# State-space segment sums: one fp32 matmul on two alternating spread tiles, in place of two fp32r matmuls on a split spread

### Which function is being tuned?

```python
dt = jax.nn.softplus(dt + dt_bias)
A = -jnp.exp(A_log)
dA = jnp.exp(dt * A)
...
def step(h, inp):
    x_t, B_t, C_t, dt_t, dA_t = inp
    h = h * dA_t[:, :, None, None] + (dt_t[:, :, None] * x_t)[..., None] * B_t[:, None, None, :]
    y = jnp.einsum('bhpn,bn->bhp', h, C_t)
    return (h, y)
...
y = ys.transpose(1, 0, 2, 3) + D_skip[None, None, :, None] * x
y = y.reshape(b, l, D_INNER)
y = y * jax.nn.silu(gate)
var = jnp.mean(y * y, axis=-1, keepdims=True)
y = y * jax.lax.rsqrt(var + EPS) * norm_w
return jnp.einsum('bld,do->blo', y, W_out)
```

### Which lines change?

The split of la is gone: la_hi, la_lo, the rounded copy of `beyond` and their semaphores. `spread` is now two fp32 tiles used in turn, part i in tile i % 2. GpSimd writes part i once the sum of part i-2 is done; the first two parts of a block are written by VectorE, both before the last convolution tile. A sum is one fp32 matmul.

```diff
-        beyond_r = sb("beyond_r", [P, P], F32R)
...
-        spread = [sb(f"spread_{n}", [P, PART, P], F32R) for n in ("hi", "lo")]
-        la_hi = sb("la_hi", [P, J, SSM_HEADS], F32R)
-        la_lo = sb("la_lo", [P, J, SSM_HEADS], F32R)
+        spread = [sb(f"spread{k}", [P, PART, P]) for k in range(2)]
...
-                            pool.wait_ge(seg_done, J * PARTS * b + i + PRIME)
-
-                            for dst, log in list(zip(spread, (la_hi, la_lo)))[q == 0:]:
-                                last = pool.tensor_tensor(
-                                    dst[:, :, :], upto[:, :].unsqueeze(1).to_broadcast([P, PART, P]),
-                                    log[:, q, p * PART:(p + 1) * PART].bitcast(F32).unsqueeze(2).to_broadcast(
-                                        [P, PART, P]), ALU.mult)
-                            last.then_inc(spread_made, 1)
+                            pool.wait_ge(seg_done, J * PARTS * b + i - 1 + PRIME)
+                            if i < 2:
+                                continue
+                            pool.tensor_tensor(
+                                spread[i % 2][:, :, :], upto[:, :].unsqueeze(1).to_broadcast([P, PART, P]),
+                                la[:, q, p * PART:(p + 1) * PART].unsqueeze(2).to_broadcast([P, PART, P]),
+                                ALU.mult).then_inc(spread_made, 1)
...
                     dve.tensor_scalar(la[:, :, :], la[:, :, :], -1.0, LOG_FLOOR, ALU.mult,
-                                      ALU.max).then_inc(la_capped, 1)
-                    dve.wait_ge(la_capped, b + 1)
-                    dve.tensor_copy(la_hi[:, :, :], la[:, :, :]).then_inc(la_hi_made, 1)
-                    dve.wait_ge(la_hi_made, b + 1)
-                    dve.tensor_tensor(la_lo[:, :, :], la[:, :, :], la_hi[:, :, :].bitcast(F32),
-                                      ALU.subtract).then_inc(la_made, 1)
-
-                def spread_high(b, p):
-
-                    if p:
-                        dve.wait_ge(seg_done, J * PARTS * b + p + PRIME)
-                    else:
-                        dve.wait_ge(la_made, b + 1)
+                                      ALU.max).then_inc(la_made, 1)
+
+                def spread_first(b, p):
+
+                    dve.wait_ge(la_made, b + 1)
+                    dve.wait_ge(seg_done, J * PARTS * b + PRIME)
                     dve.tensor_tensor(
-                        spread[0][:, :, :], upto[:, :].unsqueeze(1).to_broadcast([P, PART, P]),
-                        la_hi[:, 0, p * PART:(p + 1) * PART].bitcast(F32).unsqueeze(2).to_broadcast([P, PART, P]),
-                        ALU.mult).then_inc(high_spread, 1)
+                        spread[p][:, :, :], upto[:, :].unsqueeze(1).to_broadcast([P, PART, P]),
+                        la[:, 0, p * PART:(p + 1) * PART].unsqueeze(2).to_broadcast([P, PART, P]),
+                        ALU.mult).then_inc(first_spread, 1)
...
                     if q == 0:
-                        spread_high(b, 1)
...
-                    if q == 0:
-                        spread_high(b, 2)
-                        spread_high(b, 3)
...
                         if n == CONV_TILES - 1:
-                            spread_high(b, 0)
+                            spread_first(b, 0)
+                            spread_first(b, 1)
...
                 def segment(b, q, p):
                     i = PARTS * q + p
-                    pe.wait_ge(spread_made, J * PARTS * b + i + 1)
-                    if q == 0:
-                        pe.wait_ge(high_spread, PARTS * b + p + 1)
+                    if i < 2:
+                        pe.wait_ge(first_spread, 2 * b + i + 1)
+                    else:
+                        pe.wait_ge(spread_made, (J * PARTS - 2) * b + i - 1)
...
-                    pe.wait_ge(beyond_made, 1)
-                    for dst, start in zip(spread, (True, False)):
-                        last = pe.matmul(seg[(i + 1) % 2][:, :], beyond_r[:, :],
-                                         dst[:, :, :].rearrange("p h t -> p (h t)"), start=start, stop=not start)
-                    last.then_inc(seg_done, 1)
+                    pe.matmul(seg[(i + 1) % 2][:, :], beyond[:, :],
+                              spread[i % 2][:, :, :].rearrange("p h t -> p (h t)"),
+                              start=True, stop=True).then_inc(seg_done, 1)
```

More of the change, by code:

```diff
@@ L1311, in build_ssm @@
         dt_step = sem("dt_step")
-        la_capped = sem("la_capped")
-        la_hi_made = sem("la_hi_made")
         la_made = sem("la_made")
-        beyond_made = sem("beyond_made")
         sums_done = sem("sums_done")
@@ L1319, in build_ssm @@
         spread_made = sem("spread_made")
-        high_spread = sem("high_spread")
+        first_spread = sem("first_spread")
         seg_done = primed_sem("seg_done", "pe")
@@ L1810, in _ @@
                 dve.wait_ge(masks_made, 2)
-                dve.tensor_copy(beyond_r[:, :], beyond[:, :]).then_inc(beyond_made, 1)
                 with dve.Fori(0, BLOCKS) as b:
```

### Where does the old version spend its time?

One profiled execution on the slowest core, in us unless ns is written; L12 is line 12 of the kernel. 1 busy time (PEld: TensorE's weight loads), 2 busy tenths in 40 slices (PEclk: granted clock), 3 DMA queues, 4 the chain that ended last, 5 costly groups with the idle time before them and its releaser, 6 DMA issues. The chain is left out here.

```text
span 1985.0 us, 27776 instructions
## 1 busy us (share of the span) xinstructions
PE 1822.2 (92%) x9420; PEld 1196.6 (60%) x9420; DVE 1315.0 (66%) x1731; ACT 1017.8 (51%) x1369; POOL 468.9 (24%) x338
## 2 busy tenths in 40 slices
PE   6979999999999999799999768989888989799998
PEld 5743334334433443587888546766766767588886
DVE  6868886887788688345334478777778687443443
ACT  4568886886788688232222264354353543352221
POOL 5630000000000000142011246506417236361110
PEclk9989999999999999799999888998998989899999
DMA  2110001000100100331011230010010100331110
GB/s 94 36 43 1 1 2 43 1 1 2 43 1 2 64 1 1 130 109 57 13 63 64 78 109 1 28 37 11 21 32 11 53 0 21 122 112 64 64 43 22
DMA packets 36503, 79.38 MB, mean 40 GB/s; under 512 B 3376, under 2 KB 3504, under 8 KB 36272
## 3 DMA queue, kind: packets, MB, share of 16 engines
q1 hardware_dynamic: 36400, 78.00, 11.6%
HBM read 61.21 MB, written 16.78 MB: 39 GB/s over the span
## 5 line engine op out<-in xcount | busy, mean ns | idle before, releaser
L549 ACT ACTIVATE at_probs<-at_slot 128x1024 f32<-128x1024 f32 x512 | 496.6, 1029 | 128.7 <-PE at_slot L694 125.6
L694 PE MATMUL at_slot<-at_q_stack,k_stack 128*128 128x512 f32 x1024 | 318.5, 425 | 6.1 <-ACT at_probs L549 5.0
L694 PEld LDWEIGHTS at_slot<-at_q_stack,k_stack 128*128 128x128 f32 x1024 | 168.2, 188 | 245.0 <-ACT at_probs L549 184.9
L588 DVE TENSOR_TENSOR at_sums<-at_sums,at_probs 128x2048 f32<-128x2048 f32 x128 | 295.1, 2305 | 16.7 <-ACT at_probs L549 14.6
L1098 PE MATMUL f_gu_ps<-f_u_hi,f_gu_hi 128*128 128x512 f32 x704 | 281.6, 400 | 10.4 <-issue 7.2
L1098 PE MATMUL f_gu_ps<-f_u_lo,f_gu_hi 128*128 128x512 f32 x704 | 281.4, 400 | 0.0
L705 PE MATMUL at_pv<-at_probs,v_all 128*32 128x512 f32 x2048 | 272.7, 605 | 0.1
L588 DVE TENSOR_TENSOR at_sums<-at_probs 128x2048 f32<-128x2048 f32 x64 | 146.8, 2294 | 104.5 <-ACT at_probs L549 104.5
L1026 DVE SCALAR_TENSOR_TENSOR f_h<-f_gu_ps,f_scale,f_act_g 128x512 f32<-128x512 f32 x88 | 66.0, 750 | 215.2 <-ACT f_act_g L967 215.0
L967 ACT ACTIVATE f_act_g<-f_gu_ps,f_scale 128x512 f32<-128x512 f32 x88 | 60.6, 689 | 236.4 <-PE f_gu_ps L1098 236.4
L1098 PEld LDWEIGHTS f_gu_ps<-f_u_hi,f_gu_hi 128*128 128x128 f32 x704 | 134.4, 191 | 44.0 <-issue 9.2
(11 more groups left out here) (228 smaller groups left out, 3252.4 us busy)
## 6 DMA issues: line engine op xcount, KB each, us to landing
f_stage<-w_ffn SPq DMA_DIRECT2D x22, 512.0 KB, 3.8
f_stage<-w_ffn SPq DMA_DIRECT2D x22, 256.0 KB, 4.0
qkv_x<-x SPq DMA_DIRECT2D x16, 256.0 KB, 2.6
at_y<-x SPq DMA_DIRECT2D x4, 1024.0 KB, 5.5
x_next<-x_after_attention SPq DMA_DIRECT2D x4, 1024.0 KB, 7.9
f_y<-x_after_attention SPq DMA_DIRECT2D x4, 1024.0 KB, 5.6
x_next<-x_after_ffn SPq DMA_DIRECT2D x4, 1024.0 KB, 6.8
ss_res<-x_after_ffn SPq DMA_DIRECT2D x16, 256.0 KB, 2.6
```

Of the source, the lines that this page charges most:

```text
L549: act.activation(wide, slots[i % 3][:, :, :].rearrange("p h t -> p (h t)"), ACT.Exp, scale=SCALE).then_inc(exp_done, 1)
L588: dve.tensor_tensor(acc[:, :], first, probs[:, n % RING, :], ALU.add).then_inc(dve_added, 1)
L694: last = pe.matmul(slots[i % 3][:, h, :], k_stack[:, g, s * P:(s + 1) * P], q_stack[g % 2][:, 2 * half + h, :], start=True, stop=True)
```

### How long did it take before?

| | |
|---|---|
| median of 3 runs | 1989.6 us |
| the profiled execution | 1986.7 us, span 1985.0 us |
| TensorE busy | 1822.2 us (92%) |
| VectorE busy | 1315.0 us (66%) |
| ScalarE busy | 1017.8 us (51%) |
| GpSimd busy | 468.9 us (24%) |
| mean granted TensorE clock | 0.96 of full speed |

### What was expected?

TensorE was taken to bound the state-space stage. From 1989.6 us, -7 for later chunks, +4 for first chunks and -5 for half clock gave 1982; it said 1983 us, range 1968 to 2000 us.

### Faster or slower?

New time over old: 0.988, so faster.

The changed kernel takes 1964.65 us (median of 4 runs, 1963.75 to 1965.91) against 1988.61 us of the kernel before (4 runs, 1985.28 to 1992.13): 24 us less. The ratio is 0.988, 95% interval 0.9861 to 0.9899. That is faster, but more than was forecast, and outside of the range.

The account below looks back on a forecast made before the run.

Parts of the forecast that it names:

- half-clock stretches: TensorE matmuls of 0.63 us instead of 0.39 after idle gaps; shorter gaps should spare some: -5 us, perhaps -20 us.
- Chunk 0: The first chunk of each of the four blocks in the state-space stage: about +1 us each, +4 us in all.
- TensorE bounds the stage: State-space stage, 1285 to 1560 us of the profile: TensorE busy 247 of 275 us, so its work and idle time count.
- An fp32 sum: Each of 64 segment sums on TensorE: 0.93 us, 0.46 us more than before, +30 us if all lay on the path.
- Chunks 1 to 3: The 12 later chunks of the state-space stage: about -0.6 us each, -7 us in all.
- The mechanism: In later chunks the sums' waits for GpSimd, 14.4 us in 16 places, go, and VectorE's chain to y_lo gets shorter.
- little more: Spreads, a rounding and a subtraction less on VectorE were said to give little more; no size was given.
- The way to the other side: All fp32 passes land on TensorE's path, low-clock stretches stay: 16 us added, 2005 us; slower by over 0.3% had 0.28.

### Why was the prediction right in direction and wrong in size?

The main cause of the 24 us is a dependence. In the kernel before, the one pair of spread tiles made GpSimd write two spreads (about 3 us beside VectorE's work) between two sums that TensorE reached 0.6 to 2.4 us apart, so that TensorE waited, and behind a part of such waits it ran at half clock. With fp32r matmul pairs as before and two writes by GpSimd for each sum, but two tiles in turn, the kernel took 1960.9 us; the same on one tile took 1977.6 us, 17 us more (21 us by the ratios to each one's own runs of the kernel before), and the sums waited 21.2 us for GpSimd instead of 2.2. In this pair chunk 0, the first of a block, differs a little as well. The kernel before with one of its two spreads left out in chunks 1 to 3 took 1975.5 us, 13 us less, and its trace shows the gain behind chunk 0 alone.

The second cause is chunk 0. The kernel on one tile in which VectorE writes only the first part there took 1977.6 us, 11 us less than the kernel before, in which VectorE wrote the hi spreads (of the rounded la) of all four parts, three of them between its other work. The two traces place 5 us of this in chunk 0 itself and 3 us behind it; the split of la is gone as well, so the 11 us are argued and not isolated.

The fp32 passes take about 6 us back: 1966.9 us with them against 1960.9 us with two fp32r matmuls, all else the same. The intervals of these two ratios overlap (0.9852 to 0.9903, 0.9807 to 0.9864). With single writes the medians, 1964.7 and 1958.8 us, differ by 6 us too and the ratios by 9 us, and there the intervals lie apart (0.9861 to 0.9899, 0.9811 to 0.9854). So -11, -17, -2 for single writes, +6 make -24; by the ratios the same four are -11.5, -21, -0.6 and +9.3.

Two steps of the prediction failed. The half-clock stretches were put at -5 us, with -20 us as a mere possibility, and about -20 us came from there. Chunk 0 was put at +4 us, and it became 7.8 us shorter.

Point by point:

- That TensorE bounds the stage, so that its idle time and its work both count, held: it was busy for 116 of 130 us before and 122 after, and its idle time from the first sum to the last product fell from 51 to 27 us.
- An fp32 sum was put at 0.93 us against 0.47 us, 30 us for all 64. It takes 0.86 us against 0.46 to 0.47 us, so about 25 us are added. The Trainium skill, page "FP8 and Floating Point Precision", section "TensorE Precision Notes", gives true fp32 four passes; 0.86 us against 0.23 us for one fp32r matmul, 3.7 times as long, agrees. That most of it would not lengthen the kernel was right as well; 16 to 19 of the 25 us were given back.
- Chunks 1 to 3 were put at -7 us and the half clock at -5 us, perhaps -20 us, 12 us together for the likeliest case. The two traces show -18 us behind chunk 0. The mechanism was right in the main: GpSimd's wait goes, and in chunk 2 y_lo comes before it is needed and the projection no longer starts at half clock. Over all chunks its waits for y_lo stayed (9.4 us before, 10.6 us after). The size of the clock's part was what failed. The distances between matmuls in half clock exceeded the normal ones by 35.9 us before and 15.8 us after over the stage, so 20 us came from there, about 17 us of them in chunks 1 to 3. What is left there, shorter waits less longer sums, is about -1 us and not -7: the two misses in part cancelled, which was luck. I had taken the low stretches as something that might shrink; they vanished nearly altogether, from 71.7 to 3.4 us.
- Chunk 0 was put at +4 us, +1 for each of the four. This was the step with the wrong sign: the first four sums and the products behind them got 7.8 us shorter. I counted the longer sums and took the spreads that VectorE no longer writes there for "little more". One of them waited for TensorE's third sum (0.98 us idle, and 0.69 us of work) ahead of the masking of mix, and TensorE's products waited for the masks, 1.6 us in block 1, and then ran partly at half clock. The low stretch that began there, 10.2 us in block 1, reached into chunk 1 and was the longest of the block; the prediction tied the low clock to the waits behind the late sums and gave chunk 0 no share of it.
- The way to the other side (all fp32 passes on the path and the low stretches staying, 2005 us) didn't come about in either half. The passes themselves are part of what keeps the clock: with fp32r matmuls on the same tiles, half clock came back for 31 and 34 us in two kernels, and with fp32 it was 3.4 us at most in three. Which property of the passes does it stays open.
- The second tile, which the diff makes much of, is not needed in the changed kernel: one fp32 tile gave 1962.8 us. What mattered is that GpSimd's writing between two sums fits in the gap, and one spread does (1.04 us at its shortest, 1.27 us on average on one tile).

Open: whether fp32 holds the clock because its passes are dense work, or only because a TensorE that reaches VectorE's results later waits less for them (10.6 us against 15.2 us for y_lo). The runs change both at once. Chunk 0 alone was not tried, and what the rounding and the split of la cost VectorE was not measured by itself.

### What carries over to other kernels?

Where a tile has one buffer, compare the time of its rewriting (here 3 us for two writes) with the shortest gap of the consumer between two uses; either a second buffer or a shorter rewriting closes it, and both are no better than one. Price a small wait of TensorE with the slow stretch that follows it in the same trace, and look whether one does: here two waits of together 2.5 us came with matmuls of 0.63 instead of 0.39 us for 5 us, and a single one of 1.1 us later in the same block with none. Look for what began each slow stretch before you credit it to a change. Work added to TensorE where it waits anyway can cost much less than its duration: 25 us of passes cost 6 to 9 us.

### What was unexpected of the hardware?

- Idle times of TensorE of only 1.0 and 1.5 us, with 0.7 us of work between them, came with 6.9 us at a granted clock of 0.51, which began with the second. An idle time of 1.12 us by itself, in chunk 3 of the same block, came with none.
- In the stage where TensorE was busy for 116 of 130 us the granted clock was 0.93, at 122 of 130 us it was 1.00, and at 119 to 121 of 130 us, with fp32r sums on two tiles, 0.95 to 0.99.
- Writing every spread twice on GpSimd (139.0 us busy instead of 63.6) lengthened VectorE's masking by 7% (1222 to 1304 ns), and the kernel by 2 us in the medians, which the runs don't resolve.
